# Top-k attention masks divided by columns, an earlier check of a head's last tiles, and deformable taps spread by row groups

**Profiler page.** The page is one execution under the profiler, slowest core; times in us unless marked ns, Lnnn a source line. Parts: engine busy times, 40 slices in busy tenths (PEclk is TensorE's granted clock), DMA queues, the critical chain, the costliest instruction groups (busy, mean ns, idle before and its releaser), DMA issues. The chain is left out here.

```text
span 29344.0 us, 609317 instructions
## 1 busy us (share of the span) xinstructions
PE 25121.0 (86%) x191144; PEld 11522.2 (39%) x191145; DVE 25467.1 (87%) x142697; ACT 22890.5 (78%) x28537; POOL 21987.3 (75%) x8074
## 2 busy tenths in 40 slices
PE   7979888988888888888858888888888888988858
PEld 5743333333333333333323333333333333333322
DVE  6869888998989998989778888898889898999875
ACT  2248888888888888888738888888888888888823
POOL 0039888988888898888718888898889888988800
PEclk8989999999999999999969999999999999999969
DMA  1010000000000000000110000000000000000011
GB/s 49 14 70 6 6 6 5 6 6 6 5 6 6 5 6 6 6 5 6 33 56 6 5 6 6 6 5 6 6 6 5 6 6 6 6 5 6 6 60 42
DMA packets 125766, 385.26 MB, mean 13 GB/s; under 512 B 24964, under 2 KB 83220, under 8 KB 110040
## 3 DMA queue, kind: packets, MB, share of 16 engines
q1 hardware_dynamic: 118968, 324.00, 3.4%
q10 hardware_dynamic: 2432, 12.85, 0.1%
HBM read 207.77 MB, written 129.00 MB: 11 GB/s over the span
## 5 line engine op out<-in xcount | busy, mean ns | idle before, releaser
L234 POOL TENSOR_SCALAR Z<-S,M 128x3136 uint8<-128x3136 f32 (+1 forms) x2512 | 20641.7, 8223 | 2861.2 <-PE banks L338 2509.6
L512 DVE MAX8 C<-S 128x8 f32<-128x112 f32 x89600 | 18942.3, 267 | 2211.7 <-ACT S L423 1588.9
L453 ACT ACTIVATE W<-banks 128x1024 f32<-128x1024 f32 (+1 forms) x9524 | 9792.2, 1029 | 1946.9 <-PE banks L338 1875.9
L423 ACT COPY S<-banks 128x896 f32<-128x896 f32 (+1 forms) x12800 | 10249.7, 820 | 1131.2 <-DVE C L512 529.3
L291 PE MATMUL banks<-K,Q 96*128 96x448 bf16 x22400 | 6484.6, 367 | 2061.8 <-ACT W L453 1375.7
L329 PE MATMUL banks<-Q,K 99*128 99x512 bf16 (+2 forms) x22550 | 6360.1, 366 | 906.8 <-ACT W L453 485.0
L374 PE MATMUL banks<-W,V 128*32 128x512 f32 (+1 forms) x45100 | 6779.5, 576 | 108.9 <-ACT W L456 78.9
L338 PE MATMUL banks<-NEG,Z 128*128 128x128 bf16 (+3 forms) x64350 | 6217.8, 222 | 0.0
L338 PEld LDWEIGHTS banks<-NEG,Z 128*128 128x128 fp8e4 (+1 forms) x64350 | 5034.2, 100 | 2027.5 <-issue 218.6
L329 PEld LDWEIGHTS banks<-Q,K 99*128 99x128 bf16 (+1 forms) x22550 | 1632.9, 99 | 5644.9 <-ACT S L423 2436.3
L338 PE MATMUL banks<-NEG,ZA 128*128 128x128 bf16 (+1 forms) x16100 | 3590.7, 223 | 0.0
(11 more groups left out here) (226 smaller groups left out, 16544.6 us busy)
## 6 DMA issues: line engine op xcount, KB each, us to landing
K<-k_parts SPq DMA_DIRECT2D x130, 147.0 KB
Q<-q_parts SPq DMA_DIRECT2D x130, 147.0 KB
q_parts<-pj_parts SPq DMA_DIRECT2D x24, 784.0 KB, 4.8
k_parts<-pj_parts SPq DMA_DIRECT2D x24, 784.0 KB, 8.2
V<-v_rows SPq DMA_DIRECT2D x130, 112.5 KB, 7.5
v_rows<-pj_vt SPq DMA_DIRECT2D x8, 1800.0 KB, 14.5
att<-OS SPq DMA_DIRECT2D x772, 18.0 KB
K<-k_parts SPq DMA_DIRECT2D x130, 98.0 KB
```

Source lines behind the costliest of these rows:

```text
L234: pool.tensor_scalar(mask_at(tile)[0:rows, :].bitcast(U8), m.S[0:rows, slot(tile), :], m.M8[0:rows, side(i), t, 31:32], None, ALU.is_lt).t ...
L423: act.copy(m.S[0:rows, slot(tile), at:at + CW * w].rearrange("p (a n) -> p a n", a=w), m.AB[0:rows, pair(score_at[a]):pair(score_at[a]) + ...
L453: ins = act.activation(m.W[:, e % 4, 0:n_banks, :], m.AB[:, b:b + n_banks, :], ACT.Exp)
L512: ins = dve.max(m.C[0:rows, tile % 2, TOP_AT + k:RANKED:CHUNKS], m.S[0:rows, slot(tile), CHUNK * k:CHUNK * k + CHUNK])
```

**Old kernel.**

| | before |
|---|---|
| median of 3 runs | 29346.96 us |
| time of the profiled execution | 29345.8 us |
| its span | 29344.0 us |
| TensorE busy | 25121.0 us (86%) |
| VectorE busy | 25467.1 us (87%) |
| ScalarE busy | 22890.5 us (78%) |
| GpSimd busy | 21987.3 us (75%) |
| instructions | 609317 |

**Computes.**

```python
# deformable: 16 groups of 4 channels, 3x3 points, offsets and weights from om
acc = w00 * gather(h0i, w0i) + w01 * gather(h0i, w0i + 1) + w10 * gather(h0i + 1, w0i) + w11 * gather(h0i + 1, w0i + 1)
core = (acc * mask[..., None]).sum(axis=4).reshape(N, H, W, C)
out = core @ out_w.T + out_b
...
# attention: B = 8, N = 3136, 8 heads of 8, k = 32, two layers
scores = jnp.einsum('bhqd,bhkd->bhqk', q, kk) * scale
vals, idx = jax.lax.top_k(scores, k)
w = jax.nn.softmax(vals, axis=-1)
vg = jnp.take_along_axis(v[:, :, None, :, :], idx[..., None], axis=3)
out = jnp.einsum('bhqk,bhqkd->bhqd', w, vg)
```

**Change tried.** Each mask is now cut at column 2432 of 3136: GpSimd writes the first part (fp8) of every tile, ScalarE the last 704 columns (bf16). Before, tiles went whole to one of them in a pattern of ten, ScalarE taking two. The last group of a head (tiles 20 to 24) is checked two tiles after its last one, not three. In the deformable stage the four spreads of a tap use 32 rows of the array each, into four banks, and two gathers of 448 columns take the place of four of 224; two taps of products are buffered.

```diff
-MAKERS = "PPAPPPPAPP"
+FAR = 19
+SPLIT = 128 * FAR
...
-LATE = 3
+LATE = [3] * 5 + [2]
+FLAG_AT = [2] * 5 + [3]
+COLLECT_AT = [14] * 5 + [18]
+CHECK_AT = [24] * 5 + [26]
...
-            kind = MAKERS[tile % MASKS]
-            return "D" if kind == "P" and tile >= TILES - EDGE else kind
+        def by_pool(tile):
+            return tile < TILES - EDGE
 
         def mask_at(tile):
-            x = tile % MASKS
-            k = sum((MAKERS[y] == "A") == (MAKERS[x] == "A") for y in range(x))
-            return (m.ZA if MAKERS[x] == "A" else m.Z)[:, k, :]
+            return m.Z[:, tile % MASKS, :]
+
+        def last_mask_at(tile):
+            return m.ZA[:, tile % MASKS, :]
+
+        def mask_of(tile, k, rows):
+            if k < FAR:
+                return mask_at(tile)[:, 128 * k:128 * k + rows]
+            return last_mask_at(tile)[:, 128 * k - SPLIT:128 * k - SPLIT + rows]
...
+            engine.wait_ge(z_act, tile + 1)
+            if by_pool(tile):
+                engine.wait_ge(z_pool, tile + 1)
+            else:
+                engine.wait_ge(z_pool, TILES - EDGE)
+                engine.wait_ge(z_dve, tile + 1 - (TILES - EDGE))
...
-                pool.tensor_scalar(mask_at(tile)[0:rows, :].bitcast(U8), m.S[0:rows, slot(tile), :],
+                pool.tensor_scalar(mask_at(tile)[0:rows, :].bitcast(U8), m.S[0:rows, slot(tile), 0:SPLIT],
                                    m.M8[0:rows, side(i), t, 31:32], None, ALU.is_lt).then_inc(z_pool, 1)
...
-                    if maker(NT * i + t) == "P":
+                    if by_pool(NT * i + t):
                         mask(NT * i + t)
...
-                if c == 2:
-                    for k in range(len(CHECKS)):
-                        before = tile - LATE - CHECKS[k][-1]
-                        if before >= 0 and before % NT == 0:
-                            flag(before // NT, k)
+                for k in range(len(CHECKS)):
+                    before = tile - LATE[k] - CHECKS[k][-1]
+                    if c == FLAG_AT[k] and before >= 0 and before % NT == 0:
+                        flag(before // NT, k)
...
-                                       mask_at(NT * i + t)[:, 128 * k:128 * k + rows], m.NEG[:, 0:cols],
+                                       mask_of(NT * i + t, k, rows), m.NEG[:, 0:cols],
...
-                act.activation(mask_at(tile)[0:rows, :], m.S[0:rows, slot(tile), :], ACT.Relu,
+                act.activation(last_mask_at(tile)[0:rows, :], m.S[0:rows, slot(tile), SPLIT:TOK], ACT.Relu,
                                bias=m.M8[0:rows, side(i), t, 31:32], scale=-1.0).then_inc(z_act, 1)
...
-                    if x % AP == AP - 1 and x >= AP * BEHIND and maker(x // AP - BEHIND) == "A":
+                    if x % AP == AP - 1 and x >= AP * BEHIND:
                         mask(x // AP - BEHIND)
...
-                        before = tile - LATE - CHECKS[g][-1]
-                        if k == 14 and before >= 0 and before % NT == 0:
+                        before = tile - LATE[g] - CHECKS[g][-1]
+                        if k == COLLECT_AT[g] and before >= 0 and before % NT == 0:
                             collect(before // NT, g)
-                        if k == 24 and before >= 0 and before % NT == 0:
+                        if k == CHECK_AT[g] and before >= 0 and before % NT == 0:
                             check(before // NT, g)
...
-        g = sb("g", [128, 4, CC])
-        none = sb("none", [128, 512])
+        g = sb("g", [128, 2, PAIRS, CC])
...
-        UNITS = [(ty, tx, j) for ty in range(5) for tx in range(5) for j in range(PAIRS)]
-        NU = len(UNITS)
+        TAPS = [(ty, tx) for ty in range(5) for tx in range(5)]
+        NTAPS, HALVES = len(TAPS), PAIRS // 2
...
-                def taps(u):
-                    c, i = divmod(u, NU)
-                    ty, tx, j = UNITS[i]
+                def taps(n):
+                    c, i = divmod(n, NTAPS)
+                    ty, tx = TAPS[i]
                     if i == 0:
                         pe.wait_ge(summed, SUMS * (c + 1))
-                    if u >= 4:
-                        pe.wait_ge(gathered, u - 3)
-                    pe.matmul(m.bank[u % 4][:, 0:CC], m.group[:, j, :], tap[:, c % 2, ty, tx, :],
-                              start=True, stop=True).then_inc(spread, 1)
-
-                def out(u):
-                    c, i = divmod(u, NU)
-                    j = UNITS[i][2]
-                    pe.wait_ge(gathered, u + 1)
-                    if c >= 1 and i < PAIRS:
-                        pe.wait_ge(added, PAIRS * (c - 1) + 2 * (i // 2) + 2)
-                    if i < PAIRS and j % 2 == 0:
-                        pe.matmul(m.bank[6 + j // 2][:, :], m.wout, none[:, :], start=True, stop=False)
-                    pe.matmul(out_bank(j), m.wout, g[:, u % 4, :], start=False,
-                              stop=(i >= NU - PAIRS and j % 2 == 1))\
-                      .then_inc(out_mm, 1)
+                    if n >= 1:
+                        pe.wait_ge(gathered, HALVES * n)
+                    for j in range(PAIRS):
+                        own = slice(32 * j, 32 * j + 32)
+                        mm = pe.matmul(m.bank[j][:, 0:CC], m.group[own, :], tap[own, c % 2, ty, tx, :],
+                                       start=True, stop=True)
+                    mm.then_inc(spread, 1)
+
+                def out(n):
+                    c, i = divmod(n, NTAPS)
+                    for j in range(PAIRS):
+                        if j % 2 == 0:
+                            pe.wait_ge(gathered, HALVES * n + j // 2 + 1)
+                            if i == 0 and c >= 1:
+                                pe.wait_ge(added, PAIRS * (c - 1) + j + 2)
+                        mm = pe.matmul(out_bank(j), m.wout, g[:, n % 2, j, :], start=(i == 0 and j % 2 == 0),
+                                       stop=(i == NTAPS - 1 and j % 2 == 1))
+                        if j % 2 == 1:
+                            mm.then_inc(out_mm, 1)
 
                 for c in range(2):
                     for r in range(R):
                         offsets(c, r)
-                for u in range(NU * NCH):
-                    c, i = divmod(u, NU)
-                    taps(u)
-                    if u >= 2:
-                        out(u - 2)
-                    if c + 2 < NCH and i >= 44 and i % 2 == 0 and (i - 44) // 2 < R:
-                        offsets(c + 2, (i - 44) // 2)
-                out(NU * NCH - 2)
-                out(NU * NCH - 1)
+                for n in range(NTAPS * NCH):
+                    c, i = divmod(n, NTAPS)
+                    taps(n)
+                    if n >= 1:
+                        out(n - 1)
...
@@ -1026,15 +1038,17 @@
                     dve.tensor_tensor(at, at, prod[:, :, half(h)].rearrange("p (a b) n -> p a b n", a=3), ALU.add)\
                        .then_inc(summed, 1)
 
-                def gather(u):
-                    c, i = divmod(u, NU)
-                    ty, tx, j = UNITS[i]
-                    dve.wait_ge(spread, u + 1)
-                    if u >= 4:
-                        dve.wait_ge(out_mm, u - 3)
-                    dve.tensor_tensor(g[:, u % 4, :].rearrange("p (h w) -> p h w", w=WID),
-                                      vp[:, j, c * CR + ty:c * CR + ty + CR, tx:tx + WID],
-                                      m.bank[u % 4][:, 0:CC].rearrange("p (h w) -> p h w", w=WID), ALU.mult)\
+                def gather(n, a):
+                    c, i = divmod(n, NTAPS)
+                    ty, tx = TAPS[i]
+                    two = slice(2 * a, 2 * a + 2)
+                    if a == 0:
+                        dve.wait_ge(spread, n + 1)
```

More of the change, by code:

```diff
@@ L165, in slot @@
             return t % RING
-        def maker(tile):
-            kind = MAKERS[tile % MASKS]
-            return "D" if kind == "P" and tile >= TILES - EDGE else kind
+        def by_pool(tile):
+            return tile < TILES - EDGE
         def mask_at(tile):
-            x = tile % MASKS
-            k = sum((MAKERS[y] == "A") == (MAKERS[x] == "A") for y in range(x))
-            return (m.ZA if MAKERS[x] == "A" else m.Z)[:, k, :]
-        def masks_made(engine, tile):
[L177 to L180, removed]
+            return m.Z[:, tile % MASKS, :]
[5 more added lines that the diff above has]
+            return last_mask_at(tile)[:, 128 * k - SPLIT:128 * k - SPLIT + rows]
+        def masks_made(engine, tile):
+            engine.wait_ge(z_act, tile + 1)
[4 more added lines that the diff above has]
+                engine.wait_ge(z_dve, tile + 1 - (TILES - EDGE))
         def checks_to(i, t):
@@ L486, in _ @@
             for tile in range(max(TILES - BEHIND, 0), TILES):
-                if maker(tile) == "A":
-                    mask(tile)
+                mask(tile)
             sums(len(sets) - 1)
@@ L553, in mask @@
                         dve.wait_ge(e_mm, mask_freed(tile))
```

(73 more changed lines are left out.)

**Forecast.** TensorE bounds the deformable stage, VectorE after the change; in the heads no engine is full and unevenness costs. 29347 - 240 (deformable stage) - 650 (heads) = about 28450 us, range 27900 to 29000.

**Effect.** Faster: a run takes 4.9% less time than it did.

| | before | after |
|---|---|---|
| median | 29348.92 us (29338.96 to 29354.51) | 27904.96 us (27902.74 to 27911.05) |
| ratio | | 0.9509, interval 0.9492 to 0.9525 |
| gathers of the deformable stage, first to last start | 251.9 to 1629.0 us: 1377 | 250.7 to 1381.9 us: 1131 |
| first searches of layer 1 | 1972.9 to 14512.1 us: 12539 | 1728.9 to 13688.7 us: 11960 |
| first searches of layer 2 | 15386.4 to 27929.8 us: 12543 | 14562.9 to 26480.5 us: 11918 |

The kernel is 1444 us faster. By the first and last start of the gathers and of VectorE's 89600 searches (28 a tile), 246 us of it come from the deformable stage and 579 + 625 = 1204 us from the heads of the two layers; together 1450 us, so the stages between them are nearly as long as before. A tile of the heads went from 25082 / 3200 = 7.84 us to 7.46 us.

What follows compares the result with a forecast made beforehand.

Steps and rivals of the forecast that it cites:

- The deformable stage: Gathers and spreads: spreads run side by side, VectorE sets the pace, 84 us a row group instead of 101; gain 240 us.
- Long masks stop TensorE: Heads: TensorE outruns its three bank pairs during a 2922 ns mask; most of 218 us in 4000 goes (0.42 us a tile).
- The rival: Heads, from a follow-up: GpSimd's shorter masks bring the gain; whole tiles in quarters would take 29300 to 29700 us; no chance given.
- The cost to ScalarE: Heads: 704 columns take 0.66 to 0.8 us every tile instead of 0.58 on average, adding 0.07 to 0.2 us a tile.
- the strongest way to slower: Heads: ScalarE in the loop with TensorE is the limit, added 0.2 us a tile lands whole: 29750 us; slower 0.07.
- The sum of the heads: Heads, 3200 tiles: smoother masks and earlier check, less ScalarE's added work, save net about 0.2 us a tile, 650 us.
- the check: Heads: the earlier check frees the ring sooner; half of ScalarE's 89 us of waits in 4000 is counted as saved.
- the masks: Heads: cutting by columns removes most of 218 us in 4000 (0.42 us a tile), less 0.07 to 0.2 added to ScalarE.

**Why the prediction was right, and which term was too small.**

**Outcome and main cause.** 29348.92 us became 27904.96 us, 1444 us less. The main cause is that ScalarE no longer leaves TensorE waiting behind a long mask of 2.92 us; such a mask stopped TensorE, and behind most of the stops its granted clock fell as well. With masks cut by columns alone the kernel took 28432.9 us (917 us less); the same cut with ScalarE's parts of four tiles written one behind the other, 3.25 us at a time, took 29295.7 us (54 less); and the old sharing by whole tiles, with ScalarE's masks merely chopped in five and spread over four tiles, took 28559.5 us (some 785 less). The rest is 343 us for the earlier check (alone: 29006.9 us) and 246 us for the deformable stage (read from the traces, not run alone).

**Direction and range: right.** Forecast were 28450 us, 27900 to 29000, and faster with 0.89. The time lies 5 us above the low end: the gain was 1.6 times the forecast one, and that the range still holds it is narrow.

**The deformable stage: right in mechanism and size, as far as the traces go.** Forecast were 240 us, 84 us a chunk with VectorE as the new limit and a gather of 617 ns; measured 246 us, 82.6 us a chunk, VectorE 191.86 of 200 us busy, a gather of 623 ns. The four spreads of a tap on separate quarters of the rows do run side by side: 1448 of 405 ns in 121.5 us of busy time. Of the 18 us that a chunk became shorter, VectorE's busy time fell by some 8 (172.21 of 200 us in 101 us, 191.86 of 200 in 82.6) and its waits by the other 10; no run has the side-by-side spreads or the wider gathers alone. The Trainium skill, page "TensorE: Matmul & The Clock Gate", section "Part 3: Packing small matmuls — row/col tiling", says that matmuls of 32 rows in distinct row groups run concurrently, and here the trace agrees. TensorE's granted clock stayed at 0.97 of full speed in 1000 to 1200 us (1.00 before), although the engine now waits in every tap.

**Long masks stop TensorE: right.** The prediction named the 218 us in 4000 (read from 5000 to 9000 us, as all such figures here) that TensorE idled for ScalarE's exponentials before the score matmuls of new tiles. After it is 59.7 us. Part of it moved: before the scores that are made again for the exponentials this wait rose from 77 to 119 us. The rival, that the gain comes from GpSimd's 6.4 us a mask in place of 8.2, falls: with GpSimd left at 8.2 us and ScalarE spread alone, 85% of the cut's gain came; with GpSimd made to write its masks two tiles at a time, nothing was lost (28421.9 against 28432.9 us). Of the last 15% it stays open how much is the remaining unevenness of the five pieces and how much is GpSimd.

**The cost to ScalarE: forecast too small, and hidden by idle time.** 0.66 to 0.8 us were forecast for 704 columns; it took 901 ns, so ScalarE got 0.90 in place of 0.58 us of masks a tile, 0.32 more and not 0.07 to 0.2. From 2922 ns for 3136 columns and 901 for 704 it is 0.83 ns a column and 316 ns for the instruction. The Trainium skill, page "ScalarE: Activation LUTs", section "Rules for kernel authors", budgets about 0.3 us for each such instruction and about 0.83 ns an element; the trace agrees. These 0.32 us, 1000 us over 3200 tiles, did not keep the cut alone from winning 917 us. ScalarE had been idle 293.9 us in 4000 before its exponentials for want of TensorE's results, and 102.7 after: the added work fits into the idle time that went away with the long masks. That is also why the strongest way to slower (29750 us, ScalarE the true limit and its added work landing whole) failed: 3444 of 4000 us busy was not full, and it is 3696 now.

**The sum of the heads: the step that was mis-sized.** "Net about 0.2 us a tile, 650 us in all" was 0.38 us a tile, 1204 us. One term was the check: half of the 89 us in 4000 that ScalarE's copies waited for a free buffer of scores is 45 us, or 280 us over the heads, and alone it gave 343. The other was the masks: "most of" 218 us in 4000, which are 0.42 us a tile, less the 0.07 to 0.2 us of work added to ScalarE. With the masks cut alone the two layers' searches took 938 us less, 0.29 us a tile, but not in the forecast way. In stops less came back than forecast: all score matmuls together waited 295 us in 4000 for exponentials before and 188 with the cut alone, 0.2 us a tile, and TensorE's idle time over the whole run fell by 354 us, 0.11 us a tile. What the prediction put at nothing is TensorE's clock: it rose from 0.929 to 0.952 in the mean, and the same 191144 matmuls had 564 us less of busy time, 0.18 us a tile (an estimate, as the records model the ends of matmuls). And there was nothing to take off for the added work of 0.32 us a tile. An engine's added work belongs in such a sum only as far as it exceeds the idle time that the engine has in the same loop.

**What stays open.** The cut and the check alone give 938 and 339 us in the heads by their traces, 1277 together; the whole change gave 1204, so that on top of the cut the check brought some 267 us. In the profile of the whole change VectorE's first search has a mean of 285 ns, in the kernel before 267 and in those of all six experiments 266 to 270. By busy time a search took 216 ns in place of 211, as neighbouring ones overlap, which is 0.1 us a tile. Whether the two belong together, and where the 285 ns come from, no run here tells. How much of the gain TensorE's clock brings by itself is open too.

**What to carry to other kernels.**

Where one engine frees the buffers that another fills, look at the longest thing it does between two of them and compare it with what the buffers hold: here a mask of 2.9 us between two of them stopped TensorE for 1.1 to 2.6 us nearly every time. Cut such work in pieces the size of the neighbours and spread them out: four pieces within one tile gave 444 us, five over four tiles some 785. Here this paid although the pieces cost more in all, as the engine had idled elsewhere for the one it held up. Look also at TensorE's granted clock behind the stops: with the masks cut alone its busy time fell by 564 us at the same number of matmuls, and its idle time by 354. Two tests separate size from shape: the same work in lumps, and the old sharing in slices.

Before work is moved to relieve an engine, delay that engine on purpose: GpSimd at 88% busy bore a delay of a tile without a mark in the time.

**What the runs showed of the hardware.**

- GpSimd's mask is nearly proportional to its columns: 8225 ns for 3136 and 6423 ns for 2432, 2.6 ns a column, against 0.83 ns a column and 316 ns of its own on ScalarE.
- A spread that uses 32 rows of the array takes no less time than one with 128 (405 against 367 ns in the records); what it brings is that four run at once, 84 ns of busy time for each.
- VectorE's product with an operand in PSUM took 384 ns for 224 columns and 623 for 448, 1.07 ns a column and about 145 ns for the instruction.
- In the kernel before, 67 stretches at TensorE's lower clock (1.2 in place of 2.4 GHz), 324 us in 4000, begin behind 102 long masks of ScalarE. Where TensorE stood 2.27 us its clock fell behind the stop, and two score matmuls there took 0.81 us together; behind a stop of 1.14 us it stayed at the full clock, and two of them took 0.55 us.
